# Routing rows to experts inside the first attention, with a fixed memory region for each expert

## The diff under test

The eight experts get fixed regions of ROOM rows each in xrows and yrows, so the place of a row no longer depends on the totals of the experts before it. The turns of the attention are taken in twos (four batches, a group): in one VectorE picks the group's experts, in the next TensorE ranks its rows and VectorE works out places; counts of earlier groups run on in pick_sum. GpSimd's turns scatter a finished group, four DMAs before one normalisation and four before another. Picking and placing of the last group, and its eight scatters, stay behind the attention. SyncE zeroes yrows in pieces during the attention and only the row tails of xrows behind it, and loads and stores each tile with a DMA of its own at an address read from a table into a register. The weights of the two experts need only one exponential.

```diff
+ROOM = 33 * 128
+FILL = (8 * ROOM + 8 * 128) // 128 // 16
             with sp.Fori(0, PAIRS) as i:
                 sp.wait_ge(xh_done, i + 3)
                 sp.dma_start(rows_all[:, bass.ds(2 * i, 2), :], xf[:, :, :]).then_inc(xf_stored, 16)
+                sp.dma_start(yrows[bass.ds(i * FILL * P, FILL * P), :].rearrange("(t p) d -> p t d", p=P),
+                             zeros[:, :].unsqueeze(1).broadcast_to([P, FILL, D])).then_inc(y_filled, 16)
...
+                def rows_at(g, k):
+                    return sp.value_load(L.rows_at[0:1, bass.ds(g * HALF + k, 1)], min_val=0, max_val=L.ne * ROOM + (L.ne - 1) * P)
                 def load(g, h):
-                    sp.dma_start(xg[:, h * HALF:(h + 1) * HALF, :], tiles_of(xrows, g)).then_inc(L.rows_loaded[h], 16)
+                        for k in range(HALF):
+                            sp.dma_start(xg[:, h * HALF + k, :], xrows[bass.ds(rows_at(g, k), P), :]).then_inc(L.rows_loaded[h], 16)
+                def store(g, h):
+                        for k in range(HALF):
+                            sp.dma_start(yrows[bass.ds(rows_at(g, k), P), :], ysb[:, h * HALF + k, :]).then_inc(L.rows_stored[h], 16)
...
+                    sp.wait_ge(L.tails_ready, 1)
+                    for e in range(L.ne):
+                        at = sp.value_load(L.tail_at[0:1, e:e + 1], min_val=0, max_val=(L.ne - 1) * ROOM + NB * P)
+                        sp.dma_start(xrows[bass.ds(at, P), :], zeros[:, :]).then_inc(L.zero_filled, 16)
+                    sp.wait_ge(L.zero_filled, 16 * (L.ne + 1))
+                    sp.wait_ge(y_filled, 16 * PAIRS)
+                    sp.wait_ge(L.rows_placed, 16 * 2 * (NB - 4))
+                    sp.wait_ge(L.last_rows_placed, 16 * 2 * 4)
...
+            def place_group(g, k, done):
+                pool.wait_ge(placed, g + 1)
+                pool.wait_ge(xf_stored, 16 * (2 * g + 2))
+                for b in range(4 * g, 4 * g + 4):
+                    nc.gpsimd.indirect_dma_start(xrows, bass.IndirectOffsetOnAxis(L0.place[:, k * NB + b:k * NB + b + 1], 0),
+                                                 rows_all[:, b, :], None).then_inc(done, 16)
...
-            with pool.Fori(1, PAIRS - 1) as i:
-                body(i)
+            for i in range(PAIRS - 1):
+                g = i // 2 - 2 if i % 2 == 0 else -1
+                root(i + 1, 2 if i == 0 else 4, var_ready, rstd_ready)
+                pool.wait_ge(v_ready, 4 * i + 4)
+                copy_contexts(i + 1)
+                if g >= 0:
+                    place_group(g, 0, L0.rows_placed)
+                normalise(2 * i + 1, 1)
+                if g >= 0:
+                    place_group(g, 1, L0.rows_placed)
+                normalise(2 * i + 2, 0)
             root(PAIRS, 2, var_ready, rstd_ready)
             normalise(NB - 1, 1)
+            place_group(PAIRS // 2 - 2, 0, L0.rows_placed)
             root(PAIRS + 1, 2, var_ready, rstd_ready)
+            place_group(PAIRS // 2 - 2, 1, L0.rows_placed)
+            for k in range(2):
+                place_group(PAIRS // 2 - 1, k, L0.last_rows_placed)
...
-            place_rows(L0, xrows)
...
+            def best_expert(k, left, top):
+                nc.vector.tensor_reduce(top, left, AX_X, ALU.max)
+                dve.drain()
+                nc.vector.tensor_tensor(pick_eq[:, :, :], left, top.unsqueeze(2).broadcast_to([P, 4, NE0]), ALU.is_equal)
+                dve.drain()
+                nc.vector.tensor_tensor(pick_eq[:, :, :], pick_eq[:, :, :], order0, ALU.mult)
+                dve.drain()
+                nc.vector.tensor_reduce(pick_of[:, k, :], pick_eq[:, :, :], AX_X, ALU.max)
+                dve.drain()
+                nc.vector.tensor_tensor(pick[:, k, :, :], order0, pick_of[:, k, :].unsqueeze(2).broadcast_to([P, 4, NE0]), ALU.is_equal)
+                dve.drain()
+            def pick_first(g):
...
+            def pick_second(g):
...
+            def positions():
...
+            def places(g):
...
             def residual(b, picks=None):
                 row = row_of(b)
                 nc.vector.tensor_tensor(row, row, bo0[:, :], ALU.add).then_inc(wo_part, 1)
+                if picks is not None:
+                    pick_second(picks).then_inc(picked, 1)
                 dve.wait_ge(wo_ready, b + 1)
...
                 if not last:
                     subtract_max(b0 + 2, 0)
+                if picks is not None:
+                    pick_first(picks)
+                if place is not None:
+                    places(place)
+                if not last:
                     sums(b0 + 2, 0)
-                residual(b1)
+                residual(b1, picks)
...
-            with dve.Fori(2, PAIRS - 1) as i:
-                body(i)
-            body(PAIRS - 1, last=True)
+            with dve.Fori(1, PAIRS // 2 - 1) as j:
+                body(2 * j, picks=j - 1)
+                body(2 * j + 1, place=j - 1)
+            body(PAIRS - 2, picks=PAIRS // 2 - 2)
+            body(PAIRS - 1, last=True, place=PAIRS // 2 - 2)
...
+            dve.drain()
+            pick_first(PAIRS // 2 - 1)
+            pick_second(PAIRS // 2 - 1)
...
+            positions()
+            places(PAIRS // 2 - 1)
+            dve.wait_ge(t_ready, 4 * NB)
+            tile_tables()
+            result_weights()
...
-            route(L0, logits0[:, :, :], ne_small[:, 3, 0:NE0])
...
+            def ranks0(g, counts=False):
+                pe.wait_ge(picked, g + 1)
+                both, sums = (v[:, :, :].rearrange("p b e -> p (b e)") for v in (pick_both, pick_sum))
+                nc.tensor.matmul(ps[:, 4, RANKS:RANKS + 4 * NE0], tri, both, start=True, stop=False)
+                mm = nc.tensor.matmul(ps[:, 4, RANKS:RANKS + 4 * NE0], ones[:, :], sums, start=False, stop=True)
...
-                        pe.wait_ge(L.rows_loaded[t * m // HALF], 16 * (i + 1))
+                        pe.wait_ge(L.rows_loaded[t * m // HALF], 16 * L.loads * (i + 1))
...
-            ranks(L0)
             experts(L0)
```

More of the change, by code:

```diff
@@ L45 @@
 V1 = 256
+ROOM = 33 * 128
+FILL = (8 * ROOM + 8 * 128) // 128 // 16
+RANKS = 64
+COUNTS = 96
 EARLY = 5
@@ L105, with __init__ @@
 class Experts:
-    def __init__(self, nc, ctx, name, ne, slots, width, per_step):
+    def __init__(self, nc, ctx, name, ne, slots, width, per_step, loads):
         self.ne, self.slots, self.width = ne, slots, width
@@ L112, in __init__ @@
         self.tiles = self.rows // P + ne
-        self.per_step = per_step
+        self.per_step, self.loads = per_step, loads
         self.steps = TURN // per_step
@@ L129, in __init__ @@
         self.weights_at = sb("weights_at", [P, self.tiles], I32)
+        if slots == 2:
+            self.rows_at, self.tail_at = sb("rows_at", [P, self.tiles], I32), sb("tail_at", [P, ne], I32)
+            self.tails_ready, self.last_rows_placed = sem("tails_ready"), sem("last_rows_placed")
         self.rows_loaded = [sem(f"rows_loaded{s}") for s in range(2)]
@@ L178, in build @@
         xf = sb("xf", [P, 2, D])
-        logits0 = sb("logits0", [P, NB, NE0])
+        logits0 = sb("logits0", [P, 4, NE0])
+        pick = sb("pick", [P, 2, 4, NE0])
+        pick_eq, pick_rest, pick_both, pick_sum, pick_pos = (sb(f"pick_{k}", [P, 4, NE0]) for k in ("eq", "rest", "both", "sum", "pos"))
+        pick_at = sb("pick_at", [P, 2, 4, NE0])
+        pick_of = sb("pick_of", [P, 2, 4])
+        room_of = sb("room_of", [P, NE0])
         ln_a = (sb("lna_st", [P, 4, 6]), sb("lna_mv", [P, 4, 2]), sb("lna_v", [P, 4]), sb("lna_y", [P, 4]))
         minus_half = sb("minus_half", [P, 4])
-        L0 = Experts(nc, ctx, "l0", NE0, 2, 512, 1)
+        L0 = Experts(nc, ctx, "l0", NE0, 2, 512, 1, HALF)
         rows_all = sb("rows_all", [P, NB, D])
         zeros = sb("zeros", [P, D])
-        xrows = nc.dram_tensor("xrows", (L0.tiles * P, D), F32, kind="Internal").ap()
-        yrows = nc.dram_tensor("yrows", (L0.tiles * P, D), F32, kind="Internal").ap()
+        xrows = nc.dram_tensor("xrows", (NE0 * ROOM + NE0 * P, D), F32, kind="Internal").ap()
+        yrows = nc.dram_tensor("yrows", (NE0 * ROOM + NE0 * P, D), F32, kind="Internal").ap()
         ew0 = sb("ew0", [P, NE0 * 3 * 512])
@@ L224, in build @@
         shared_h = qT[:, :, :].rearrange("p c q -> p (c q)").rearrange("p (c n) -> p c n", c=4)
-        L1 = Experts(nc, ctx, "l1", NE1, 1, D, 2)
+        L1 = Experts(nc, ctx, "l1", NE1, 1, D, 2, 1)
         xrows1 = nc.dram_tensor("xrows1", (L1.tiles * P, D), F32, kind="Internal").ap()
@@ L255, in build @@
         rl_ready, rl_done = sem("rl_ready"), sem("rl_done")
+        y_filled, picked, placed = sem("y_filled"), sem("picked"), sem("placed")
         out_done = sem("out_done")
@@ L301, in _ @@
             sp.wait_ge(zeros_set, 1)
-            for L, rows in ((L0, xrows), (L1, xrows1)):
+            for L, rows, n in ((L0, xrows[NE0 * ROOM:NE0 * ROOM + NE0 * P, :], NE0), (L1, xrows1, L1.tiles)):
                 sp.dma_start(rows.rearrange("(t p) d -> p t d", p=P),
```

(183 more changed lines are left out.)

1 line of the change is left out of this document (removed).

## The computation

```python
x = x + xattn0(layernorm(x), ctx)          # 16 heads of 64, 77 keys per batch
xf = layernorm(x)
probs = softmax(xf @ gate_w.T)             # 8 experts
topw, sel = top_k(probs, 2); topw /= sum(topw)
combine = sum(one_hot(sel, 8) * topw[..., None], axis=1)
gate, up = split(einsum('th,efh->etf', xf, gate_up_w))      # F = 512
out = einsum('eth,te->th', einsum('etf,ehf->eth', up * gelu(gate), down_w), combine)
x = x + out
x = x + xattn1(layernorm(x), ctx);  x = x + experts1(layernorm(x))   # 16 experts, one per row
```

## The kernel as it stood

| | |
|---|---|
| median of 3 runs | 1253.03 us (1242.73 to 1255.93) |
| the profiled execution's own time | 1252.91 us |
| its span | 1250.8 us |
| TensorE busy | 1021.5 us (82%) |
| GpSimd busy | 575.0 us (46%) |
| VectorE busy | 626.3 us (50%) |
| 0 to 450 us: TensorE busy, granted clock | 422.08 us, 0.98 |
| 480 to 520 us: TensorE busy, granted clock | 0.00 us, 0.50 |
| 570 to 800 us: TensorE busy, granted clock | 192.82 us, 0.91 |

### Its profile

The page is one execution under the profiler, slowest core; times in us unless marked ns, Lnnn a source line. Parts: engine busy times, 40 slices in busy tenths (PEclk is TensorE's granted clock), DMA queues, the critical chain, the costliest instruction groups (busy, mean ns, idle before and its releaser), DMA issues.

```text
span 1250.8 us, 23965 instructions
## 1 busy us (share of the span) xinstructions
PE 1021.5 (82%) x7922; PEld 775.3 (62%) x7922; DVE 626.3 (50%) x1263; ACT 518.2 (41%) x1076; POOL 575.0 (46%) x723
## 2 busy tenths in 40 slices
PE   6999999999999810059999993489888889896994
PEld 5677677777777610059999991256555555454863
DVE  4565556655565350012222222498899898461222
ACT  2555655555555400024434431245455456421530
POOL 0212122222212127755555545476677664276556
PEclk9999999999999855579999995588899899798998
DMA  9900000000000001111111111300000000001424
GB/s 343 307 9 4 4 4 8 4 4 4 8 4 4 5 17 52 51 45 52 50 42 50 42 35 34 139 23 23 23 21 25 17 18 9 10 28 57 127 82 111
DMA packets 67972, 59.30 MB, mean 47 GB/s; under 512 B 6176, under 2 KB 62752, under 8 KB 67552
## 3 DMA queue, kind: packets, MB, share of 16 engines
q1 hardware_dynamic: 61792, 46.23, 11.5%
q0 software_dynamic: 6144, 12.60, 3.2%
HBM read 30.49 MB, written 24.12 MB: 44 GB/s over the span
## 4 chain that ended last, share of the span: by engine, by line
PE 60%; POOL 14%; DVE 9%; issue 9%; ACT 3%; DMA 3%; POOLq 1%; DVEq 1%; SPq 0%; ACTq 0%
PE ps L1391 11%; POOL xrows L403 7%; PE ps L1251 6%; PE ps L1214 6%; PE ps L1404 5%; PE ps L1242 5%; PE ps L1231 5%; PE ps L1277 5%; PE ps L1219 4%; PE ps L1477 3%; POOL ew L535 2%; POOL oT L479 2%; PE ps L1483 2%; DVE smax L1082 1%; DVE sc L1084 1%
## 5 line engine op out<-in xcount | busy, mean ns | idle before, releaser
L369 POOL TENSOR_TENSOR sc<-sc,rinv 128x616 f32<-128x616 f32 x64 | 76.5, 1216 | 294.7 <-DVE rinv L845 294.7
L1021 DVE TENSOR_TENSOR kbd<-ps,qT 128x512 f32<-128x512 f32 (+1 forms) x96 | 60.0, 625 | 285.4 <-PE ps L1391 278.5
L1391 PE MATMUL ps<-qT,rows_all 128*128 128x128 f32 x1344 | 171.1, 280 | 4.2 <-ACT qT L630 2.7
L1391 PEld LDWEIGHTS ps<-qT,rows_all 128*128 128x128 f32 x1344 | 160.5, 195 | 9.5 <-ACT qT L630 7.8
L415 POOL COPY rows_all<-ew 128x1024 f32 (+1 forms) x120 | 92.8, 785 | 110.0 <-PE ps L1391 97.3
L570 ACT COPY pT<-ps 77x512 f32<-77x512 f32 x128 | 71.4, 582 | 114.7 <-PE ps L1242 114.7
L403 POOL DMA_INDIRECT xrows<-rows_all,l_place x96 | 92.8, 967 | 47.5 <-issue 28.8
L1383 PE MATMUL ps<-ident,sc 128*128 128x128 f32 x120 | 29.5, 279 | 103.1 <-DMA sc<-xrows 103.1
L1477 PE MATMUL ps<-ident,sc 128*77 128x128 f32 x512 | 86.6, 308 | 16.5 <-POOL sc L464 16.0
L673 ACT COPY pT<-ps 77x512 f32<-77x512 f32 x128 | 71.4, 578 | 50.5 <-PE ps L1477 49.9
L1404 PE MATMUL ps<-rows_all,kbd 128*128 128x128 f32 x672 | 90.9, 275 | 0.1
(11 more groups left out here) (181 smaller groups left out, 2051.3 us busy)
## 6 DMA issues: line engine op xcount, KB each, us to landing
sc<-xrows SPq DMA_DIRECT2D x30, 256.0 KB, 2.7
yrows<-sc SPq DMA_DIRECT2D x30, 256.0 KB, 2.2
ew<-in_ew SPq DMA_DIRECT2D x1, 6144.0 KB, 18.5
xrows<-zeros SPq DMA_DIRECT2D x1, 4608.0 KB, 17.8
rows_all<-xf SPq DMA_DIRECT2D x32, 128.0 KB, 2.0
xrows<-zeros SPq DMA_DIRECT2D x1, 3072.0 KB, 26.3
ew<-in_ew SPq DMA_DIRECT2D x1, 3072.0 KB, 10.4
out_x<-x_res SPq DMA_DIRECT2D x8, 256.0 KB, 3.4
```

What stands on the lines that cost most here:

```text
L369: nc.gpsimd.tensor_tensor(p, p, rinv[:, s, k * HALF_HEADS:(k + 1) * HALF_HEADS].unsqueeze(2) .broadcast_to([P, HALF_HEADS, SK]), ALU.mult) ...
L1391: mm = nc.tensor.matmul(ps[:, bank, o:o + P], step_in[:, s, at:at + P], xgT[:, s, k * P:(k + 1) * P], start=True, stop=True)
```

## Timing with the edit

| | before | after |
|---|---|---|
| median, 4 runs each | 1250.07 us (1242.73 to 1255.93) | 1180.19 us (1178.01 to 1182.24) |
| the profiled execution's own time | 1252.91 us | 1178.01 us |
| its span | 1250.8 us | 1176.2 us |
| TensorE busy | 1021.5 us (82%) | 1017.3 us (86%) |
| VectorE busy | 626.3 us | 654.1 us |

What follows compares the result with a forecast made beforehand. The prediction took GpSimd, with routing and 64 scatters between attention and experts, to bound the kernel where the change acts. From 1253 us it took 75 saved there and added 7 given back in the attention: 1185 us, range 1165 to 1215.

Steps and rivals of the forecast that it cites:

- 7 us of small operations behind the last logits: Behind the attention: about 18 small VectorE operations, one rank product and four more operations take 7 us, last places near 451.
- eight scatters of 1.26 us: Behind the attention on GpSimd: eight scatters at 0.96 + 0.30 = 1.26 us make 10 us, to 461.
- 8 to 9 us to the first step: Between last scatter and first expert step: 5 us as before plus 3 to 4; TensorE starts near 470 us.
- four separate loads: Ahead of the first expert step: four loads instead of one add 3 to 4 us.
- I take 1 us for each of seven double turns, 7 us: Inside the attention: time given back for added VectorE and TensorE work, 1 us per two turns, 7 us in all.
- 2 us for nine small VectorE operations: Every second pair of batches in the attention: VectorE does nine more operations ahead of the residual addition, about 2 us.
- VectorE's wait of 1.91 us for the projection: In the attention: the residual addition waited 1.91 us before the change; the added VectorE operations come ahead of it.
- four scatters of 1.26 us: In the attention: GpSimd's 8.80 us idle before the normalisation is enough for four scatters.
- near 1 us for one such read and issue: Expert stage on SyncE: estimated near 1 us, from a 0.41 us store issue and no row for the register load.
- 1.39 us as the limit: Expert stage: eight register loads and issues per four steps, 11.2 us, stay hidden up to 1.39 us each.
- The named way to slower: Expert stage: register load with issue costs SyncE 2.2 us, 116 us more, kernel near 1301; slower by over 1% 0.05.
- the term of the attention alone: Inside the attention: the 7 us given back, 1 us for each of seven double turns.

## Review

### Why the prediction was right, and which term was off

The main cause of the 70 us is GpSimd's issue time of the scatters, which stood alone between the attention and the experts and now lies in GpSimd's idle time inside the attention. With the scatters alone put back behind the attention the kernel took 1238.63 us instead of 1180.19, and the stretch from the last logits to the first expert step grew from 25.2 to 86.0 us; with the old routing as well, in the kernel before, it was 101.1.

- **What remains behind the attention.** The prediction reckoned 7 us of small operations behind the last logits, eight scatters of 1.26 us and 8 to 9 us to the first step, which puts that step near 470 us. Measured: 7.5 us, last issue at 461.58, 8.3 us, first step at 469.84. In the 8 to 9 us, 3 to 4 stood for four separate loads, without a row for them; they measured 3.1 (8.3 instead of 5.2). The right way to the size was the chain: remaining operations counted one by one, not a share of busy time.
- **What is given back in the attention.** This is the term that was mis-sized: "I take 1 us for each of seven double turns, 7 us". Measured, a double turn (two turns of two batches) went from 50.93 to 51.38 us, 0.45, and the stretch from the third turn to the last logits grew by 2.6 us; that the last logits came at the same moment in both profiled executions (444.49 and 444.62 us) is because the one of after reached its third turn 2.4 us earlier, at 61.49 instead of 63.92. The prediction reckoned 2 us for nine small VectorE operations ahead of the residual addition, and read VectorE's wait of 1.91 us for the projection as all the room there was. The operations took 3.7 us (309.98 to 313.70), since two of them took 0.73 and 1.10 us, and moved the addition by 2 us. But the room that counts ended later, at the transposition of the next turn's rows, and TensorE had products queued almost until then: 0.2 us showed there, and TensorE then waited 0.2 us less for ScalarE. That used the room up: with the second pick done twice, 1.32 us more on VectorE made the turn 1.31 us longer, 0.23 of which came back in the next one. What is left of the cost, 0.45 us a double turn, is as large as TensorE's own two rank products: with five pairs in place of one the double turn grew by 1.78 us, 0.445 a pair. A kernel without the pair was not run.
- **Scatters in GpSimd's idle time.** GpSimd's idle time of 8.80 us before a normalisation took four scatters of 1.26 us, as forecast; double turns are 51.38 us with the scatters inside and 51.38 with them outside. On why such issues hold GpSimd while SyncE's are short, the Trainium skill, "DMA: Bandwidth & Descriptors", section "SWDGE vs HWDGE vs iDMA", says that software on a GpSimd core computes the descriptors of GpSimd's DMAs and dedicated hardware those of SyncE's; the traces are in line with that, with 0.96 us for one scatter's issue on GpSimd and 0.34 us for one load's on SyncE, but no run here sends the same DMA from both.
- **SyncE's single loads and stores.** Each tile is now loaded and stored by a DMA of its own, at an address read into a register. The prediction took near 1 us for one such read and issue, with no row for the read, and 1.39 us as the limit. The stores measured 1.18 us and the loads up to 1.31, so they stayed hidden, by some 0.1 to 0.2 us each. The named way to slower was real: with one register load more for each, 1.74 us apart, the expert stage grew by 41 us and the kernel to 1216.95 us.
- **The total.** 1253 - 75 + 7 was 1185; in the profiled pair it was 75.9 less behind the attention and 1.3 more elsewhere, so the spans differ by 74.6 us. Of these, 2.4 are the earlier third turn; without it the pair gives 72.2, 75.9 less and 3.7 more. The medians differ by 69.9, since the profiled execution of before lay 2.8 us above its median and that of after 2.2 below. That the forecast of 68 us less lies so near to 69.9 is in part luck: the term of the attention alone was 4 us too large. The start of the kernel also varied by some 3 us between kernels alike in that part (61.5 to 64.6 us to the third turn), so no gain there is read from one pair of traces.

### What to carry to other kernels

When one engine issues a long row of DMAs between two stages, ask which of them could be issued before the last input exists: fixed regions made the place of a row independent of later rows, and that is what let 56 of 64 scatters move. Price work added to a busy loop at the engine that sets the loop's period, here TensorE: an addition on another engine costs only what reaches the first engine's next wait for it (here 0.2 of 2 us), and that wait is to be found in the timeline; the other engine's own next wait does not tell it. Count what the issues of a queue take against the steps that have to hide them (here 1.18 to 1.31 us each against 1.39) before splitting one large transfer into addressed pieces.

### What the runs showed of the hardware

Small VectorE operations on two tiles of SBUF waited for GpSimd's multiplications: the two of 32 elements a row that took 0.73 and 1.10 us ended at 310.97 and 312.15 us, just behind the two GpSimd multiplications that ran back to back from 309.72 to 312.10; a reduction, which reads one tile, began at 309.98, inside the first multiplication, and took 0.19. With no scatter inside the attention the two took 0.73 and 1.10 us as well, and in the last group of that kernel, while GpSimd issued scatters one after another, 0.19 and 0.21; so it is the multiplication and not the DMA issue that holds them. The Trainium skill, "SBUF — State Buffer", section "Who interferes with whom", says that a VectorE instruction with two SBUF inputs contends with a GpSimd instruction that reads SBUF, and that the port pair which they share is an exclusive lock; the trace agrees, with the ends just named.

Reading an address from SBUF into a register of SyncE is not a small thing beside an issue of 0.34 us: one read more ahead of each DMA moved the issues from 1.18 to 1.74 us apart, 0.56 us for the load itself (0.27 us in the chain of waits) and the register arithmetic behind it.
